# First projection turned unrounded: parts split at the evacuation, doubling moved to the attention's loads

**Profile.** The page is one execution under the profiler, slowest core; times in us unless marked ns, Lnnn a source line. Parts: engine busy times, 40 slices in busy tenths (PEclk is TensorE's granted clock), DMA queues, the critical chain, the costliest instruction groups (busy, mean ns, idle before and its releaser), DMA issues. The chain is left out here.

```text
span 3656.8 us, 49426 instructions
## 1 busy us (share of the span) xinstructions
PE 3094.4 (85%) x14285; PEld 2393.7 (65%) x14317; DVE 2055.6 (56%) x4921; ACT 1843.6 (50%) x4872; POOL 1183.8 (32%) x3425
## 2 busy tenths in 40 slices
PE   7737776677777766785999998999999999999989
PEld 5526666566666655683444444788888888888864
DVE  3369888888888879868411111334334344343345
ACT  3499998799999988960201000322323323222221
POOL 1177776577777766730100000001001001010000
PEclk9855555555555555555999999999999999999989
DMA  5600000000000000003100000000000000000001
GB/s 169 191 27 19 19 18 18 18 19 18 19 26 19 18 18 18 1 2 111 40 0 0 0 0 23 29 12 17 29 0 29 11 17 15 14 29 11 1 16 47
DMA packets 85059, 99.26 MB, mean 27 GB/s; under 512 B 4980, under 2 KB 62712, under 8 KB 82288
## 3 DMA queue, kind: packets, MB, share of 16 engines
q1 hardware_dynamic: 84852, 97.31, 8.3%
HBM read 67.93 MB, written 29.36 MB: 27 GB/s over the span
## 5 line engine op out<-in xcount | busy, mean ns | idle before, releaser
L932 ACT ACTIVATE a_junk_act<-a_exps,a_thr 128x256 bf16<-128x256 f32 (+2 forms) x1536 | 923.1, 614 | 1.1 <-POOL a_thr L879 1.1
L683 PEld LDWEIGHTS a_ps_o<-v_all,a_pT 128*128 128x128 f32 x2560 | 573.3, 333 | 14.4 <-ACT x_all L953 7.6
L683 PE MATMUL a_ps_o<-v_all,a_pT 128*128 (+1 forms) x2560 | 561.4, 366 | 11.4 <-ACT a_pT L945 11.4
L1550 POOL TENSOR_TENSOR a_probs<-a_probs,a_rinv 128x1024 f32<-128x1024 f32 x64 | 121.5, 1899 | 1116.9 <-DVE a_rinv L1576 1116.9
L642 PE MATMUL a_ps_s<-a_kT,a_qT 64*128 64x384 f32 (+3 forms) x512 | 146.0, 616 | 373.1 <-ACT a_exps L914 359.2
L642 PEld LDWEIGHTS a_ps_s<-a_kT,a_qT 64*128 64x128 f32 x512 | 69.2, 296 | 431.0 <-ACT a_exps L914 399.5
L1373 PE MATMUL a_ps_p<-a_xT_high,a_w_low 128*128 128x512 f32 (+1 forms) x768 | 316.5, 412 | 6.9 <-DVE a_w_low L1561 6.9
L1489 ACT ACTIVATE a_probs<-a_probs 128x1024 f32<-128x1024 f32 x64 | 67.9, 1061 | 497.6 <-DVE a_probs L1569 497.6
L932 ACT ACTIVATION_READ_ACCUMULATOR a_junk_act<-a_exps,a_thr 128x1 f32 x1536 | 308.5, 201 | 0.0
L1602 DVE TENSOR_TENSOR x_all<-a_ps_y,x_all 128x512 f32<-128x512 f32 (+1 forms) x128 | 88.6, 692 | 378.3 <-PE a_ps_y L1455 378.3
L1376 PE MATMUL a_ps_p<-a_xT_high,a_w_high 128*128 128x512 f32 (+1 forms) x768 | 300.8, 392 | 0.0
(11 more groups left out here) (218 smaller groups left out, 6229.1 us busy)
## 6 DMA issues: line engine op xcount, KB each, us to landing
qT_scratch<-p_turned SPq DMA_DIRECT2D x32, 512.0 KB, 3.6
a_qT<-qT_scratch SPq DMA_DIRECT2D x64, 256.0 KB, 2.8
a_loaded<-in_w1T SPq DMA_DIRECT2D x8, 1536.0 KB, 6.3
kT_scratch<-p_turned SPq DMA_DIRECT2D x16, 512.0 KB, 4.7
a_kT<-kT_scratch SPq DMA_DIRECT2D x32, 256.0 KB, 3.5
a_loaded<-in_wo1T SPq DMA_DIRECT2D x8, 1024.0 KB, 4.8
xT_all<-in_qw_gu SPq DMA_DIRECT2D x4, 1376.0 KB, 5.8
p_xT<-in_xT SPq DMA_DIRECT2D x16, 256.0 KB, 2.6
```

Source lines behind the costliest of these rows:

```text
L683: last = nc.tensor.matmul(ps_o[:, col + j * HD0:col + (j + 1) * HD0], pT[:, bank, j * P:(j + 1) * P], v_all[:, i, kb, :], start=(x == 0 an ...
L932: last = nc.scalar.activation(junk_act[:, c, j, 0:L], exps[u][:, j, col:col + L], ACT.Sign, bias=thr[:, u, j:j + 1], scale=-1.0, accum_out ...
```

**Starting point.**

| what | value |
|---|---|
| median of 3 runs | 3658.91 us |
| the profiled execution's own time | 3658.62 us |
| its span in the trace | 3656.8 us |
| busy over the whole span: PE, DVE, ACT, POOL | 85%, 56%, 50%, 32% |
| 80 to 100 us (20 us): PE busy, granted clock, DMA share | 18.60 us, 1.00, 0.70 |
| 140 to 160 us (20 us): PE busy, granted clock, DMA share | 14.64 us, 0.98, 0.69 |
| 160 to 180 us (20 us): PE busy, granted clock, DMA share | 6.07 us, 0.59, 0.57 |
| 300 to 400 us (100 us): PE, ACT busy, granted clock | 77.48 us, 95.40 us, 0.50 |

**Task.**

```python
# B = 4, Sq = 512, H = 32, HKV = 8, HD = 16
q = (hidden_states @ Wq.T).reshape(B, Sq, H, HD).transpose(0, 2, 1, 3)
k = (hidden_states @ Wk.T).reshape(B, Sq, HKV, HD).transpose(0, 2, 1, 3)
v = (hidden_states @ Wv.T).reshape(B, Sq, HKV, HD).transpose(0, 2, 1, 3)
...
qr = apply_rope(q, cos, sin)      # x * cos + rotate_half(x) * sin
kr = apply_rope(k, cos, sin)
draft = jnp.einsum('bhqd,bhkd->bhqk', qr, kr)
...
_, draft_indices = jax.lax.top_k(draft, num_remain)   # 128 per row
...
out = jnp.einsum('bhqk,bhkd->bhqd', attn, v)
return out.transpose(0, 2, 1, 3).reshape(B, Sq, Dm) @ Wo.T
```

**Patch.** The rotated rows are turned once, unrounded: 5 blocks of 128 columns for a tile. At the evacuation ScalarE writes the rounded part to `high` and VectorE the residual to `low`; each is stored by 5 DMAs of 64 KB, undoubled. The attention's loads read each stored row two times, with 8 DMAs for a group. The stage is unrolled over the 16 tiles, the first x tile is loaded ahead of the weights, the first tile's matmuls wait for one slice of the weights at a time, and the load of x for tile n + 3 is issued behind the stores of tile n.

```diff
-def project_layer0(nc, a, ident, v_all, qT_dram, kT_dram):
+def tiles_in_line(step, ahead):
+    for n in range(-ahead, NB * TT):
+        def has(stage, by):
+            if 0 <= n + by < NB * TT:
+                stage((n + by) // TT, (n + by) % TT)
+        step(has, n)
+
+def project_layer0(nc, a, ident, v_all, q_dram, k_dram):
...
-        stack = m.sbuf("stack", [P, 2, (QB + KB) * P])
-        turned = m.sbuf("turned", [P, GROUPS, GROUP, P])
+        high = m.sbuf("high", [P, 2, BLOCKS, P], F32R)
+        low = m.sbuf("low", [P, 2, BLOCKS, P], F32R)
...
+            def load(b, t):
+                n = b * TT + t
+                if n >= 2:
+                    sp.wait_ge(projected, n - 1)
+                sp.dma_start(xT[:, n % 2, :, :], src[:, :, n, :]).then_inc(x_in[n % 2], 16)
+
+            def store(part, done, stored, x, b, t):
+                n = b * TT + t
+                sp.wait_ge(done, n + 1)
...
+                for h in range(D // P):
+                    sp.dma_start(q[h * HEADS:(h + 1) * HEADS, :, tokens], rows[:, h, :]).then_inc(stored[n % 2], 16)
+                sp.dma_start(k[:, :, tokens], rows[:, D // P, :]).then_inc(stored[n % 2], 16)
+
+            load(0, 0)
             for k in range(KC):
-                sp.dma_start(w[:, k, :], a["wqkvT"][k * P:(k + 1) * P, :]).then_inc(weights_in, 16)
-            sp.dma_start(rope[:], a["rope"]).then_inc(weights_in, 16)
...
+                sp.dma_start(w[:, k, :], a["wqkvT"][k * P:(k + 1) * P, :]).then_inc(w_in[k], 16)
+            sp.dma_start(rope[:], a["rope"]).then_inc(rope_in, 16)
+
+            def step(has, n):
+                has(lambda b, t: store(high, high_done, high_stored, 0, b, t), 0)
+                has(lambda b, t: store(low, low_done, low_stored, 1, b, t), 0)
+                if n + 3:
+                    has(load, 3)
...
         @block.tensor
-            pe.wait_ge(weights_in, 16 * (KC + 1))
...
                 for k in range(KC):
+                    if n == 0:
+                        pe.wait_ge(w_in[k], 16)
                     nc.tensor.matmul(ps_q[:, s, :], xT[:, s, k, :], w[:, k, 0:D], start=(k == 0), stop=(k == KC - 1))
...
-            def transpose(b, t):
-                s, k2 = t % 2, b * 2 + t // 2
-                pe.wait_ge(low_done[s], after(k2 + 1))
-                for g in range(GROUPS):
...
+            def turn(b, t):
+                n = b * TT + t
+                pe.wait_ge(summed, n + 1)
+                if n >= 2:
+                    pe.wait_ge(low_done, n - 1)
+                for k in range(BLOCKS):
+                    last = nc.tensor.transpose(ps_t[:, n % 2, k * P:(k + 1) * P], roped[:, n % 2, k * P:(k + 1) * P],
+                                               ident[:])
+                last.then_inc(turned, 1)
+
+            def step(has, n):
                 has(project, 2)
+                has(turn, 1)
...
         @block.vector
+            def low_part(b, t):
...
+                nc.vector.tensor_tensor(low[:, s, :, :], blocks_of(s), high[:, s, :, :].bitcast(F32), ALU.subtract)\
+                    .then_inc(low_done, 1)
+
+            def step(has, n):
                 has(rotate, 2)
+                has(low_part, 1)
...
         @block.scalar
+            for n in range(NB * TT):
+                s = n % 2
+                act.wait_ge(turned, n + 1)
...
+                nc.scalar.activation(high[:, s, :, :], blocks_of(s), ACT.Copy).then_inc(high_done, 1)
...
 def attend_layer0(nc, a, ident, ident16, v_all, q_dram, k_dram, o_all, rsum):
...
             def load(i, s):
-                for c in range(R0 // 2):
-                    sp.dma_start(qT[:, s, c, :].bitcast(F32), qT_dram[bass.ds((i * 2 + c) * P, P), :]).then_inc(heads_in[s], 16)
-                sp.dma_start(kT[:, s, :].bitcast(F32), kT_dram[bass.ds(i * P, P), :]).then_inc(heads_in[s], 16)
+                for j in range(R0):
+                    parts = q_dram[bass.ds(i, 1), j].rearrange("o x d n -> o (x d) n")
+                    sp.dma_start(qT[j % 2 * (P // 2):(j % 2 + 1) * (P // 2), s, j // 2, :].bitcast(F32),
+                                 parts.broadcast_to([2, 2 * HD0, S])).then_inc(heads_in[s], 16)
+                for r in range(R0):
+                    part = k_dram[bass.ds(i, 1), r % 2]
+                    sp.dma_start(kT[r * 2 * HD0:(r + 1) * 2 * HD0, s, :].bitcast(F32),
+                                 part.broadcast_to([2, HD0, S])).then_inc(heads_in[s], 16)
...
-                    pe.wait_ge(heads_in[s], 16 * (R0 // 2 + 1) * (ii * (IN_TURN // 2) + g // 2 + 1))
+                    pe.wait_ge(heads_in[s], 16 * 2 * R0 * (ii * (IN_TURN // 2) + g // 2 + 1))
...
-    qT_dram = nc.dram_tensor("qT_scratch", [NB * H0 // 2 * P, S], F32).ap()
-    kT_dram = nc.dram_tensor("kT_scratch", [NB * G0 * P, S], F32).ap()
+    q_dram = nc.dram_tensor("q_scratch", [NB * G0, R0, 2, HD0, S], F32).ap()
+    k_dram = nc.dram_tensor("k_scratch", [NB * G0, 2, HD0, S], F32).ap()
```

More of the change, by code:

```diff
@@ L281, in _ @@
                                  stop=True).then_inc(spread, 1)
-def project_layer0(nc, a, ident, v_all, qT_dram, kT_dram):
+def tiles_in_line(step, ahead):
[5 more added lines that the diff above has]
+def project_layer0(nc, a, ident, v_all, q_dram, k_dram):
     W = D + 2 * KV0
-    QB, KB = H0 // 2, G0
-    GROUP = 8
-    GROUPS = (QB + KB) // GROUP
+    QK = D + KV0
+    BLOCKS = QK // P
+    HEADS = P // HD0
     with ExitStack() as ctx:
@@ L301, in project_layer0 @@
         xT = m.sbuf("xT", [P, 2, KC, P])
-        cosed = m.sbuf("cosed", [P, 2, D + KV0])
-        sined = m.sbuf("sined", [P, 2, D + KV0])
-        roped = m.sbuf("roped", [P, 2, D + KV0])
-        stack = m.sbuf("stack", [P, 2, (QB + KB) * P])
-        turned = m.sbuf("turned", [P, GROUPS, GROUP, P])
+        cosed = m.sbuf("cosed", [P, 2, QK])
+        sined = m.sbuf("sined", [P, 2, QK])
+        roped = m.sbuf("roped", [P, 2, QK])
+        high = m.sbuf("high", [P, 2, BLOCKS, P], F32R)
+        low = m.sbuf("low", [P, 2, BLOCKS, P], F32R)
@@ L307, in project_layer0 @@
         ps_q = m.psum("ps_q", [P, 2, D])
         ps_kv = m.psum("ps_kv", [P, 2, 512])
-        ps_t = m.psum("ps_t", [P, 2, GROUP * P])
-        weights_in = m.sem("weights_in")
+        ps_t = m.psum("ps_t", [P, 2, 2 * D])
+        w_in = m.sems("w_in", KC)
+        rope_in = m.sem("rope_in")
         x_in = m.sems("x_in")
[L312 to L320, removed]
-        block = ctx.enter_context(nc.Block())
[L324 to L338, removed]
+        projected = m.sem("projected")
+        rotated = m.sem("rotated")
+        summed = m.sem("summed")
+        turned = m.sem("turned")
+        high_done = m.sem("high_done")
+        low_done = m.sem("low_done")
+        high_stored = m.sems("high_stored")
+        low_stored = m.sems("low_stored")
@@ L340, in _, with blocks_of @@
+        block = ctx.enter_context(nc.Block())
+        def blocks_of(s):
+            return ps_t[:, s, 0:QK].rearrange("p (k c) -> p k c", c=P)
         @block.sync
         def _(sp):
-            for k in range(KC):
-                sp.dma_start(w[:, k, :], a["wqkvT"][k * P:(k + 1) * P, :]).then_inc(weights_in, 16)
-            sp.dma_start(rope[:], a["rope"]).then_inc(weights_in, 16)
-            start_ahead(sp, stored)
-            src = a["xT"].rearrange("(k p) (b t c) -> p k b t c", p=P, b=NB, t=TT)
@@ L348, in load @@
[L348 to L352, removed]
-                for g in range(GROUPS):
[L354 to L366, removed]
+            src = a["xT"].rearrange("(k p) (n c) -> p k n c", p=P, c=P)
+            def load(b, t):
[3 more added lines that the diff above has]
+                sp.dma_start(xT[:, n % 2, :, :], src[:, :, n, :]).then_inc(x_in[n % 2], 16)
@@ new lines, in store @@
+            def store(part, done, stored, x, b, t):
+                n = b * TT + t
+                sp.wait_ge(done, n + 1)
+                rows = part[:, n % 2, :, :].bitcast(F32)
+                q = q_dram.rearrange("(b g) j x d c -> b x (g j) d c", b=NB)[b, x]
+                k = k_dram.rearrange("(b g) x d c -> b x g d c", b=NB)[b, x]
+                tokens = slice(t * P, (t + 1) * P)
+                for h in range(D // P):
+                    sp.dma_start(q[h * HEADS:(h + 1) * HEADS, :, tokens], rows[:, h, :]).then_inc(stored[n % 2], 16)
+                sp.dma_start(k[:, :, tokens], rows[:, D // P, :]).then_inc(stored[n % 2], 16)
@@ new lines, in _ @@
+            load(0, 0)
+            for k in range(KC):
+                sp.dma_start(w[:, k, :], a["wqkvT"][k * P:(k + 1) * P, :]).then_inc(w_in[k], 16)
[5 more added lines that the diff above has]
+                    has(load, 3)
+            tiles_in_line(step, 3)
@@ L368, in _ @@
+            for stored in (high_stored, low_stored):
+                for s in range(2):
+                    sp.wait_ge(stored[s], 16 * BLOCKS * (NB * TT // 2))
         @block.tensor
         def _(pe):
-            start_ahead(pe, projected, stack_used)
```

(69 more changed lines are left out.)

**After the run.** Run time went up by 0.63%.

The changed kernel takes 3682.47 us (median of 4 runs, 3680.66 to 3683.24) against 3659.03 us for the kernel before on the same chip: a ratio of 1.0063, 95% interval 1.0045 to 1.008. It is slower by 23.4 us; 36 us of gain had been forecast. The profiled execution's span went from 3656.8 to 3678.8 us, 22.0 us more.

A forecast was written before the change was run, and what follows sets the result against it. TensorE was taken to bound the projection stage before the change. Gains of 28 us from tile periods, 4 at the start and 6 at the end, less 2 for first loads, gave 36 us: 3623 us, range 3613 to 3641.

The forecast's parts named there:

- TensorE bounds the projection, and the change leaves 6.3 us of work for a tile: Projection stage: TensorE busy 8.7 us of an 8.9 us tile before; 5 turned blocks instead of 24 leave 6.3 us.
- The period is 7.0 us: Projection, time from tile to tile: 7.0 us, above the 6.3 us floor because x waits behind ten stores.
- the 28 us: Projection stage: gain from the shorter tile period, 15 periods saving 1.9 us each.
- The cost of an issue, 0.40 to 0.64 us: Projection, SyncE: assumed time for each of the eleven DMAs it issues for a tile, where it issued four.
- The clock could fall and make it slower: Projection, TensorE: waits for x halve the clock, a tile takes 12.6 us, kernel 3707 us; chance of slower 0.06.
- 4 us at the start and 6 at the end: Projection's ends: first matmuls run under the transfers, 3 to 4 us; shorter last turn and evacuation, some 6 us.
- The attention's first loads give 2 us back: Start of the attention: first loads take eight issues instead of three, a loss of 2 us.
- Later loads are a group ahead and cost nothing; the attention's own pace should not change: Inside the attention: loads after the first are issued a group early, cost 0, and its pace stays as before.

**Why the prediction was wrong.**

The forecast was 3623 us, 36 us less than before; the kernel takes 3682.47, 23.4 us more. The main cause of the loss is the new form of the attention's loads: cut without a leading dimension of 2, the same bytes brought the kernel to 3657.43 us, 25.0 us less and level with the kernel before. The main cause of the missing gain is that the load of x, the input tile, stands behind ten stores: issued ahead of them, alone, it brought 31.6 us. Both mended, with some padding that by itself changed nothing, the kernel takes 3627.83 us.

- **"TensorE bounds the projection, and the change leaves 6.3 us of work for a tile"**: right for the kernel before, busy 8.7 of 8.9 us for a tile; the 6.3 us held only at full clock. The turns fell from 49.3 to 11.7 us in all, but the work was 7.3 us for a tile. With x issued ahead of the stores a tile took 6.9 us, bound by SyncE's eleven issues.
- **"The period is 7.0 us"**: this step failed. That x stands behind ten stores was seen, but the wait for it was put at about a microsecond and the matmuls at full clock. From the first tile's matmuls to the last's it took 139.8 us before and after, so the 28 us came to nothing. TensorE waited 1.9 us for a tile, some 4 us ahead of every second one, and worked 7.3 us in place of 6.3: after each such wait the eight matmuls for q took 5.40 us where they take 3.60, at a granted clock of 0.91 over 80 to 100 us that was 1.00 before. Landing of x, matmuls at that clock, turns, rounding and ten stores make 17.5 us, and two tiles share it. The cost of an issue, 0.40 to 0.64 us, was misread: its upper end came from a line that holds two issues of 512 KB and a wait between them, and one of those took 0.37. That the new stores of 64 KB took 0.64 us each, 6.4 for ten, met that upper end by luck.
- **"The clock could fall and make it slower"**: the direction was right in part. In stretches of 20 us it stood at 0.83 to 0.91 from 20 to 140 us, never for a whole one at half, and the stage still ended 6.8 us earlier than before.
- **"4 us at the start and 6 at the end"**: right at the start, where the first matmul came 4.7 us earlier. The end was sized wrong: from the last matmul of the projection to the end of the stage 2.1 us were saved. Both parts of the last tile were ready at 154.0 us, but its ten stores stood behind those of the tile before and were issued until 161.7.
- **"The attention's first loads give 2 us back"**: this step failed. Eight issues in place of three were counted, and the width of a transfer was not. Behind the stage's end the first scores took 19.9 us in place of 7.1, with some 50 GB/s on 2.1 of 16 engines. Each load reads a repeated dimension of 2 outermost. The Trainium skill, page DMA: Bandwidth & Descriptors, section Why a DMA increments its semaphore by 16 and not by 1, says that the number of engines must divide the slowest dimension of both sides; by that rule these loads get 2, and the trace agrees with its 13.2% of sixteen. With the same bytes in twelve loads led by 32 or 16 rows the first scores came 8.9 us behind the stage's end.
- **"Later loads are a group ahead and cost nothing; the attention's own pace should not change"**: this step failed, and cost 14.7 us. The scores never waited for these loads. But a group's 768 KB took some 16 us, and at six of ScalarE's jumps back a load was in flight; each time ScalarE stood still for 2.7 to 2.9 us, 16.5 in all, on the engine that sets the pace (busy for 95 of 100 us there). The stretches went when the loads were cut into twelve wide ones (3657.43 us), and also when the narrow loads were issued 14 us later (3670.74 us); they stayed, 16.6 us in all, when ScalarE's loop was moved to the very instruction at which it began before (3682.28 us). That one of these loads in flight at the jump causes them is shown; that only a narrow one does is not, since no run had a wide one in flight there.

By what way it does so is not shown either. The Trainium skill, page Runtime: NRT & Kernel Launch, section Instruction fetch mechanics, says that instructions come by a DMA queue of the engine's own, and that a taken branch outside a window of two pages has to fetch first. The traces show instruction packets near the jump, so the fetch may have been held up on the engines that carry the load. But one packet stands between 437 and 441 us in the changed kernel and in the kernel before alike, at 0.5% and 0.7% of sixteen engines, though ScalarE jumped at 437.7 us in the one and at 431.7 in the other; the traces do not tell which engine it is for, and no run separated this way from others. The place of the loop alone does not decide: begun at the same instruction, it ran through its six jumps in the kernel before and stood still at all six under the narrow loads.

The numbers close. Forecast were gains of 28 us from the tiles, 4 at the start, 6 at the end and a loss of 2 at the first loads. The traces show 0, 4.7, 2.1 and a loss of 12.8, with 14.7 more lost inside the attention and 1.3 behind it, whose cause stays open: 22.0 us lost in place of 36 gained. In the medians it is 23.4.

**What to carry to other kernels.**

Look at the outermost dimension of every DMA before counting its bytes: here a repeat of 2 in front went with a transfer on two engines, and the damage may show where nobody waits for the data, on an engine at the end of its loop. Where one queue issues loads and stores, put the load that the next work needs ahead of the stores that nobody awaits. Do not count on an issue shrinking with its bytes: 0.59 to 0.61 us for a store of 64 KB here, 0.37 for one of 512 KB before. Splitting bytes into more and smaller DMAs can move the bound to the issuing engine, so count issues times their measured time against the period, and take that time from a single issue, not from a line that holds several and the waits between them.

**What the runs showed of the hardware.**

- Issuing a store of 64 KB took 0.59 to 0.61 us here, longer than one of 512 KB before (0.37 to 0.41), whose form in DRAM is another, so that form and size are not parted; a load of x of 256 KB took 0.40 to 0.45 us. With narrow loads queued, an issue itself grew: 9.56 us for four of 128 KB, where the first four took 2.35.
- A load of 768 KB on two engines, far from full DMA use (a share of 0.13), made ScalarE's jump back cost 2.7 to 2.9 us, six times of six. GpSimd's loop, of 522 instructions, stood still by 2.6 to 2.8 us at each jump in the kernel before as well, so a jump can cost this without any load; ScalarE's, of 449, did so only under one.
- After a wait of about 4 us TensorE's next eight matmuls took 5.40 us in place of 3.60, with a granted clock of 0.55 in the first 3.8 us of them and 1.00 behind. With waits of about 1 us before each tile it stayed at 1.00 and they took 3.70.
